# An audio network on one core: the token stage interleaved with the start of the first attention layer

## The chip, the cores and the metric

The kernel runs on one core of a Trainium2 chip. The metric is the device time of one execution in microseconds. Three runs of the kernel before took 1754.18, 1760.03 and 1760.44 us; the median is 1760.03 us.

## The reference, cut to what matters

32 clips of 20000 samples are turned into 125 tokens of 192 numbers each, and then pass two layers (attention and a feed-forward part each). The change is about the way from the samples to the first attention. In the reference this is:

```python
frames = x[:, idx]                        # 125 frames of 100 samples per clip
fft = jnp.fft.rfft(frames * window)       # 51 bins
power = fft.real ** 2 + fft.imag ** 2
mel = jnp.einsum('bnf,mf->bnm', power, mel_filters)        # 40 filters
out = (jnp.log(mel + 1e-06) @ dct.T) @ w_proj + b_proj     # h, 192 numbers per token
...
qkv = layernorm(h) @ w_qkv + b_qkv        # 12 heads of 64
attn = softmax(q @ k.T * 64 ** -0.5) * reattn_weights.sum((-1, -2))   # one factor per head
h = h + (attn @ v) @ w_out + b_out
```

Behind it come an attention with 12 heads of 16 with a mixture of 8 experts, and an attention with 6 heads with a last feed-forward part. Neither is touched. All arithmetic is in 32-bit floats.

## The kernel before, in words

Each engine has one instruction stream, written by hand; the streams meet at semaphores alone. A matmul of 32-bit floats is two MATMUL instructions with a weight load each, so a group of the profile counts two per matmul.

*Loads.* SP issues 14 DMAs in one go (L448 to L461): all constants (`cst`, 1087.5 KB), four small token weights (`melw`, `dct`, `wproj`, `dft`), the frames of all clips (1562.5 KB), bias rows, bias columns, `reat`, `anchor`, the weights `w0a`, `w0b` and `wo0` of the first attention, and the weights `w1` of the next layer. Two large loads for the last layer (L464, L465) wait for the first step of VectorE's setup.

*Setup.* VectorE first waits for rows, columns, `reat` and `anchor` (L1318 to L1320), makes anchor columns and the sums of the head weights (`s_set` 1), copies the product of `dct` and `wproj` out of PSUM into `combined` (`s_set` 2, L1331), takes the head factors, and multiplies `wo0` by them (`s_set` 3, L1335), for which `wo0` has to be there (`s_w0` 48, L1334). Only then does it come to the token stage. TensorE has its first spectrum behind `s_set` 2.

*Token stage* (TensorE L602 to L621, ScalarE L1121, VectorE L1340 to L1362). 8 groups of 4 clips, 500 frames a group. For a group: `spectra` (one matmul, 100 rows of weights, 500 columns moving), VectorE's `squares` (a copy out of PSUM and a product), the mel matmul (102 rows of weights, 500 columns), ScalarE's Ln, four matmuls of 40 rows of weights and 192 columns moving (one a clip), and VectorE's `token_rows`, which adds the bias into `hid`. There is one buffer each of spectrum, power and logmel. TensorE's order for group g is mel(g), spectra(g + 1), tokens(g), in a loop.

*First attention* (`first_layer`). It begins when all eight groups are in `hid`: TensorE waits for `s_set` 3, `s_hid` 8 and `s_w0` 48 (L1037 to L1039), VectorE in order behind `token_rows(7)`, GpSimd for `s_hid` 8 (L1877). VectorE measures mean and variance of group 0, GpSimd normalizes it (`deviations`, `normalized`), TensorE turns the rows of clip 0 (`rows_turned`), and then makes keys, queries and values. A clip has two halves of 6 heads each; s counts the halves. Before the loop over s TensorE does

```python
rows_turned(0); keys(0); queries(0); values(0)
rows_turned(1); keys(1); queries(1)
scores_of(0)
```

and the loop then runs for all 64 halves, with keys, queries and values made one or two halves ahead. `keys`, `queries` are 6 matmuls of 96 rows and 128 columns of weights with 125 columns moving; `values` is 2 with 384 moving.

*Filler matmuls.* At two later places (L869 and L1010) TensorE multiplies the identity with constants into a PSUM bank that nobody reads.

Of the kernel before, what the change touches and what calls it, by code (L numbers as in the profile page):

```python
# [20 lines left out]
ALU = mybir.AluOpType  # L21
ACT = mybir.ActivationFunctionType
# [18 lines left out]
TOKENS = CLIPS * T  # L41
REGION = TOKENS + 128
# [47 lines left out]
def constants():  # L90

    c = {}
    c["ident"] = np.eye(128)
    c["before"] = np.triu(np.ones((128, 128)), 1)
# [8 lines left out]
    c["pair"] = np.kron(np.eye(2), np.ones((64, 64)))  # L103
    c["tiny"] = np.full((128, 1), 1e-6)
    c["eps"] = np.full((128, NB), EPS_LN)
    c["half"] = np.full((128, 4), -0.5)
# [14 lines left out]
def build(nc, A, out):  # L121
    cols, ncols = const_columns()
    with ExitStack() as ctx:
# [31 lines left out]
        sums = sb("sums", [128, 2, 6])  # L155
        smallw = sb("smallw", [128, NB * D])
# [72 lines left out]

        frames = region3[0:FRAME, 0:TOKENS]  # L230
        spectrum = region3[0:2 * BINS, 5000:5000 + GT]
        power = region3[0:2 * BINS, 4000:4000 + GT]
        logmel = region3[0:MELS, 4500:4500 + GT]
# [44 lines left out]
        s_frames = sem("frames_loaded")  # L278
        s_w0 = sem("layer0_weights_loaded")
        s_cols = sem("columns_loaded")  # L280
# [10 lines left out]
        s_comb = sem("mfcc_projection_in_psum")  # L291
        s_hsum = sem("head_sums_in_psum")
        s_dft = sem("spectrum_in_psum")
# [153 lines left out]
        def _(sp):  # L447
            sp.dma_start(cst[:, :], A["consts"]).then_inc(s_const, 16)  # L448
            sp.dma_start(melw, A["melw"]).then_inc(s_tokw, 16)
# [3 lines left out]
            sp.dma_start(frames, A["frames"]).then_inc(s_frames, 16)  # L453
            sp.dma_start(rows[:, :], A["rows"].partition_broadcast(128)).then_inc(s_cols, 16)
# [134 lines left out]
        def _(pe):  # L589
# [1530 lines left out]
```

## Time and profile before

| | |
|---|---|
| the profiled execution | 1753.1 us |
| its span, first to last instruction | 1751.2 us |
| TensorE busy (weight loads apart) | 1653.5 us, 94% |
| VectorE, ScalarE, GpSimd busy | 839.3, 650.5, 385.5 us |
| share of the chain that ended last: TensorE | 84% |

Busy time of TensorE is modelled from pipelined matmuls, so a busy TensorE is not one at its peak; the distance from one matmul's start to the next is the better measure. The granted clock (PEclk) is 1.00 for 2.4 GHz and 0.50 for 1.2 GHz. It is drawn from recorded changes, the first of which is at 104.2 us; before it the column reads 1.00 for want of a record. Line numbers of instructions can be those of a helper: all matmuls have L591.

### The profile page before, as it was taken

To read this page: it belongs to the slowest core of one execution; us is meant where nothing else is said; L and a number is where in the kernel's file an instruction comes from. 1 tells how busy PE (TensorE), PEld (TensorE's weight loads), DVE (VectorE), ACT (ScalarE), POOL (GpSimd) and SP (SyncE) were. 2 spreads that over 40 slices of the span, in tenths; PEclk is the share of its full clock that TensorE was granted. 3 is DMA by queue.
4 is the path that set the end of the run, shared out by engine and by line. 5 is a ranking of instruction groups with operands and counts; after the bars stand their busy time and mean duration, and the time that the engine had idled before them with its cause. 6 is when DMAs were issued, how large, how long until landed. Compare 5 with 4: busy or idle time off the path is not lost.

```text
span 1751.2 us, 39959 instructions
## 1 busy us (share of the span) xinstructions
PE 1653.5 (94%) x15510; PEld 1363.5 (78%) x15511; DVE 839.3 (48%) x2254; ACT 650.5 (37%) x1860; POOL 385.5 (22%) x433
## 2 busy tenths in 40 slices
PE   3989999999999999999987999999978999989998
PEld 1468888888888788888856999999856777757676
DVE  1335555554555567777663222222226666633312
ACT  1245555555555444344411333332212333322221
POOL 0011110110111244666551000000144554101110
PEclk9999999999999999999998999999969999989997
DMA  9000000000000200010015445545430101000000
GB/s 284 0 1 1 1 1 1 1 1 1 1 2 1 103 9 2 26 30 22 20 45 168 174 168 179 172 170 179 150 112 20 37 22 35 1 13 17 25 18 4
DMA packets 51643, 97.14 MB, mean 55 GB/s; under 512 B 13763, under 2 KB 38000, under 8 KB 50448
## 3 DMA queue, kind: packets, MB, share of 16 engines
q1 hardware_dynamic: 39220, 82.77, 14.1%
q0 software_dynamic: 12288, 12.44, 2.6%
q8 instruction: 101, 1.65, 0.4%
q14 instruction: 34, 0.28, 0.0%
HBM read 78.01 MB, written 16.88 MB: 54 GB/s over the span
## 4 chain that ended last, share of the span: by engine, by line
PE 84%; issue 5%; POOL 4%; DVE 3%; DMA 2%; SPq 1%; ACT 1%; POOLq 0%; ACTq 0%; DVEq 0%
PE ps L591 76%; PE ps L690 3%; DMA region<-in_wo 1%; PE ps L547 1%; POOL rstd L1884 1%; DVE region L1540 1%; PE ps L798 1%; DVE stats L1371 1%; PE ps L845 1%; POOL region L1909 0%; PE ps L548 0%; PE ps L927 0%; POOL xn L1899 0%; PE ps L969 0%; PE ps L753 0%
## 5 line engine op out<-in xcount | busy, mean ns | idle before, releaser
L591 PE MATMUL ps<-region 32*125 32x125 f32 (+9 forms) x8848 | 785.9, 295 | 13.2 <-ACT region L1140 3.7
L591 PEld LDWEIGHTS ps<-region 32*125 32x125 f32 (+8 forms) x8848 | 679.3, 172 | 108.9 <-issue 63.0
L591 PE MATMUL ps<-xTa,region 96*128 96x125 f32 (+2 forms) x1120 | 269.4, 323 | 3.3 <-DVE region L1802 1.7
L591 PE MATMUL ps<-xTb,region 96*128 96x125 f32 (+2 forms) x1120 | 252.0, 308 | 0.0
L591 PEld LDWEIGHTS ps<-xTa,region 96*128 96x128 f32 (+1 forms) x1120 | 170.8, 190 | 54.2 <-issue 42.2
L591 PEld LDWEIGHTS ps<-xTb,region 96*128 96x128 f32 (+1 forms) x1120 | 175.5, 191 | 23.1 <-issue 23.1
L1883 POOL TENSOR_TENSOR rstd<-mv,cst 125x4 f32<-125x4 f32 x48 | 9.5, 197 | 762.9 <-DVE mv L1375 750.9
L1280 ACT ACTIVATE region<-ps 128x768 f32<-128x768 f32 x70 | 56.7, 810 | 224.9 <-PE ps L591 224.9
L1140 ACT ACTIVATE region<-ps,mneg 125x125 f32<-125x125 f32 x384 | 135.0, 384 | 5.7 <-DVE mneg L1421 5.7
L1147 ACT COPY region<-ps 125x375 f32<-125x375 f32 x128 | 54.2, 475 | 179.9 <-PE ps L690 179.9
L405 POOL TENSOR_TENSOR nudge<-cst 1x1 f32<-1x1 f32 x102 | 18.7, 183 | 461.0 <-DMA expert_rows<-region 333.3
L1694 DVE TENSOR_SCALAR region<-ps,colsm 64x128 f32<-64x128 f32 x72 | 28.9, 402 | 164.2 <-PE ps L548 164.2
L1413 DVE TENSOR_TENSOR region<-ps,rows 125x384 f32<-125x384 f32 x64 | 35.7, 557 | 123.4 <-PE ps L591 123.4
L1140 ACT ACTIVATION_READ_ACCUMULATOR region<-ps,mneg 125x1 f32 x384 | 86.6, 226 | 0.0
L1909 POOL DMA_INDIRECT region<-expert_rows,idy x64 | 78.3, 1223 | 19.1 <-issue 19.1
L591 PE MATMUL ps<-xTa,w_l 96*128 96x125 f32 x384 | 79.8, 290 | 1.8 <-ACT xTb L1171 1.8
L1131 ACT ACTIVATE region<-ps,colsm 128x125 f32<-128x125 f32 x192 | 56.1, 364 | 61.1 <-PE ps L591 61.0
L1427 DVE TENSOR_TENSOR region<-region,rsum 125x375 f32<-125x375 f32 x128 | 73.4, 573 | 4.4
L1298 ACT ACTIVATE region<-ps,region 128x500 f32<-128x500 f32 x48 | 32.5, 677 | 113.2 <-PE ps L591 113.2
L591 PE MATMUL ps<-xTb,w_l 96*128 96x125 f32 x384 | 74.3, 275 | 0.0
L591 PE MATMUL ps<-region,cst 125*32 125x125 f32 (+1 forms) x1664 | 72.3, 273 | 0.0
L591 PE MATMUL ps<-region,xTa 96*125 96x384 f32 (+1 forms) x192 | 72.3, 458 | 0.0
(224 smaller groups left out, 2288.1 us busy)
## 6 DMA issues: line engine op xcount, KB each, us to landing
region<-in_m SPq DMA_DIRECT2D x73, 576.0 KB, 3.7
region<-routed_rows SPq DMA_DIRECT2D x74, 96.0 KB, 2.8
expert_rows<-region SPq DMA_DIRECT2D x70, 96.0 KB, 2.2
region<-in_m SPq DMA_DIRECT2D x1, 4608.0 KB, 13.9
region<-in_a SPq DMA_DIRECT2D x1, 3840.0 KB, 18.7
region<-in_a SPq DMA_DIRECT2D x1, 2880.0 KB, 9.8
out<-region SPq DMA_DIRECT2D x8, 357.0 KB
region<-in_frames SPq DMA_DIRECT2D x1, 1562.5 KB
```

Source lines behind the costliest of these rows:

```text
L405: return nc.gpsimd.tensor_tensor(nudge[0:1, 1 + place:2 + place], const("half", 1)[:, 0:1], const("half", 1)[:, 0:1], ALU.add)
L591: return nc.tensor.matmul(o, lhsT, rhs, start=first, stop=last)
L690: last = nc.tensor.transpose(ps[0:T, 4 + k, m * T:(m + 1) * T], P0[0:T, s % 2, k, m, :], ident[0:T, 0:T])
L1131: last = nc.scalar.activation(QT0[:, s % 2, m, :], ps[:, fill_bank("q", s), m * T:(m + 1) * T], ACT.Identity, bias=column(BQ + 3 * (s % 2) ...
L1140: last = nc.scalar.activation(P0[0:T, s % 2, k, m, :], ps[0:T, k, m * T:(m + 1) * T], ACT.Exp, bias=mneg[0:T, s % 2, h:h + 1], scale=0.125 ...
L1147: nc.scalar.copy(PT0[0:T, k, :, :].rearrange("p m t -> p (m t)"), ps[0:T, 4 + k, 0:3 * T]).then_inc(c_tc, 1)
L1280: nc.scalar.activation(act1[:, par, :].rearrange("p (j x) -> p j x", j=FJ), ps[:, 0:FJ, 0:128], ACT.Gelu).then_inc(s_gel, 1)
L1298: nc.scalar.activation(actF[:, j, :], ps[:, j % 2, 0:GT], ACT.Gelu, bias=b1c[:, j:j + 1]).then_inc(s_fg, 1)
L1413: V.tensor_tensor(V0[0:T, s % 2, :], ps[0:T, fill_bank("v", s), 0:384], rows[0:T, c:c + 384], ALU.add).then_inc(c_ve, 1)
L1427: V.tensor_tensor(P0[0:T, s % 2, k, :, :], P0[0:T, s % 2, k, :, :], r.unsqueeze(2).to_broadcast([T, 3, T]), ALU.mult).then_inc(c_n, 1)
L1694: V.tensor_scalar(xsT[0:64, par, 128:256], ps[0:64, 6, 128:256], column(LN_T + 2, 1, 64), column(LN_T + 3, 1, 64), ALU.mult, ALU.add).then ...
L1909: G.indirect_dma_start(out=got[0:T, k, b, :], out_offset=None, in_=expert_out, in_offset=bass.IndirectOffsetOnAxis(ap=idy[0:T, k, b:b + 1] ...
```

## The change

The waits that kept the token stage and the first attention apart are taken out, and the start of the first attention is put into the order of the token stage, on each engine.

- Loads: the token weights come first, the frames in four pieces (groups 0, 1, 2 to 3, 4 to 7), each with a semaphore of its own; of the constants only the first 265 columns come early (`s_const`), the others behind the weights (`s_late`). The bias rows are split too (`s_brow`, and the rest in `s_cols`).
- TensorE begins with six matmuls of zeros by zeros (192 columns moving) into an unread bank, as soon as GpSimd has cleared `zeros`. The token stage is unrolled, with two buffers each of spectrum, power and logmel, two banks for spectra, and spectra two groups ahead. `rows_turned`, `keys`, `queries` and `values` of the first halves stand between the groups 4 to 7.
- VectorE does the setup (its seven operations unchanged) at group 5, measures group 0 at group 1, and scales `wo0` after the first maxima (`out_weights_scaled`); TensorE makes the head sums after `scores_of(0)`.
- ScalarE's Ln is unrolled, and a one-element Exp follows the last Ln.
- The places of frames, spectrum, power and logmel in SBUF move. GpSimd waits for bias rows at its first addition, and no longer for all groups.

```diff
+PIECES = [(0, 1), (1, 2), (2, 4), (4, GROUPS)]
...
-            sp.dma_start(cst[:, :], A["consts"]).then_inc(s_const, 16)
-            sp.dma_start(melw, A["melw"]).then_inc(s_tokw, 16)
+            early = cols["before"][0]
+            def frames_piece(k):
+                a, b = (GT * g for g in PIECES[k])
+                sp.dma_start(frames[:, a:b], A["frames"][:, a:b]).then_inc(s_frames[k], 16)
             sp.dma_start(dct, A["dct"]).then_inc(s_tokw, 16)
             sp.dma_start(wproj, A["wproj"]).then_inc(s_tokw, 16)
             sp.dma_start(dft, A["dft"]).then_inc(s_tokw, 16)
-            sp.dma_start(frames, A["frames"]).then_inc(s_frames, 16)
-            sp.dma_start(rows[:, :], A["rows"].partition_broadcast(128)).then_inc(s_cols, 16)
+            sp.dma_start(melw, A["melw"]).then_inc(s_tokw, 16)
+            frames_piece(0)
+            sp.dma_start(cst[:, 0:early], A["consts"][:, 0:early]).then_inc(s_const, 16)
+            frames_piece(1)
+            sp.dma_start(rows[:, 0:D], A["rows"][:, 0:D].partition_broadcast(128)).then_inc(s_brow, 16)
+            frames_piece(2)
+            frames_piece(3)
+            sp.dma_start(w0a, A["w0a"]).then_inc(s_w0, 16)
+            sp.dma_start(w0b, A["w0b"]).then_inc(s_w0, 16)
             sp.dma_start(colsm[:, 0:46], A["cols"]).then_inc(s_cols, 16)
             sp.dma_start(region1[:, 0:384], A["reat"]).then_inc(s_reat, 16)
             sp.dma_start(region1[:, 384:384 + 26], A["anchor"]).then_inc(s_anc, 16)
-            sp.dma_start(w0a, A["w0a"]).then_inc(s_w0, 16)
-            sp.dma_start(w0b, A["w0b"]).then_inc(s_w0, 16)
-            sp.dma_start(region2[:, 4608:5760], A["wo0"]).then_inc(s_w0, 16)
+            sp.dma_start(rows[:, D:2 * D + 768],
+                         A["rows"][:, D:2 * D + 768].partition_broadcast(128)).then_inc(s_cols, 16)
+            sp.dma_start(region2[:, 4608:5760], A["wo0"]).then_inc(s_wo, 16)
+            sp.dma_start(cst[:, early:ncols], A["consts"][:, early:ncols]).then_inc(s_late, 16)
             sp.dma_start(w_l1[:, :], A["w1"]).then_inc(s_w1, 16)
...
-            pe.wait_ge(s_const, 16)
+            pe.wait_ge(s_setp, 1)
+            for k in range(6):
+                mm(ps[:, 2, 0:D], zeros[:, 0:128], zeros[:, :])
             pe.wait_ge(s_tokw, 64)
-            mm(ps[0:MELS, 7, 0:D], dct, wproj).then_inc(s_comb, 1)
-            pe.wait_ge(s_set, 1)
-            mm(ps[:, 6, 0:6], const("pair"), column(HSC, 6)).then_inc(s_hsum, 1)
-            pe.wait_ge(s_set, 2)
-            pe.wait_ge(s_frames, 16)
             def spectra(g):
-                mm(ps[0:2 * BINS, 0, 0:GT], dft, frames[:, bass.ds(g * GT, GT)]).then_inc(s_dft, 1)
-            def tokens(g, more):
+                k = [i for i, (a, b) in enumerate(PIECES) if a <= g < b][0]
+                pe.wait_ge(s_frames[k], 16)
+                wait(pe, s_pow, g - 1)
+                mm(ps[0:2 * BINS, g % 2, 0:GT], dft, frames[:, g * GT:(g + 1) * GT]).then_inc(s_dft, 1)
+            def mel(g):
                 pe.wait_ge(s_pow, g + 1)
-                mm(ps[0:MELS, 1, 0:GT], melw, power).then_inc(s_mel, 1)
-                if more:
-                    spectra(g + 1)
+                wait(pe, s_log, g)
+                mm(ps[0:MELS, 6, 0:GT], melw, power[:, g % 2, :]).then_inc(s_mel, 1)
+            def tokens(g):
+                pe.wait_ge(s_combd, 1)
                 pe.wait_ge(s_log, g + 1)
                 wait(pe, s_hid, g)
                 for b in range(NB):
-                    last = mm(ps[0:T, 2 + b // 2, (b % 2) * D:(b % 2 + 1) * D],
-                              logmel[:, b * T:(b + 1) * T], combined)
+                    last = mm(ps[0:T, 4 + b // 2, (b % 2) * D:(b % 2 + 1) * D],
+                              logmel[:, g % 2, b * T:(b + 1) * T], combined)
                 last.then_inc(s_tok, 1)
-            spectra(0)
-            tokens(0, True)
-            with pe.Fori(1, GROUPS - 1) as g:
-                tokens(g, True)
-            tokens(GROUPS - 1, False)
+            def head_sums():
+                pe.wait_ge(s_set, 1)
+                mm(ps[:, 6, 0:6], const("pair"), column(HSC, 6)).then_inc(s_hsum, 1)
             def first_layer():
                 wo = wo0
                 taken = dict(k=c_ke, q=c_qe, v=c_ve)
+                mm(ps[0:MELS, 7, 0:D], dct, wproj).then_inc(s_comb, 1)
+                spectra(0)
+                spectra(1)
+                pe.wait_ge(s_const, 16)
                 def rows_turned(c):
+                    pe.wait_ge(s_combd, 1)
...
+                    if s == 0:
+                        pe.wait_ge(s_hsum_taken, 1)
...
+                    pe.wait_ge(s_set, 2)
...
-                rows_turned(0)
-                keys(0)
-                queries(0)
-                values(0)
-                rows_turned(1)
-                keys(1)
-                queries(1)
+                for g in range(GROUPS):
+                    mel(g)
+                    if g + 2 < GROUPS:
+                        spectra(g + 2)
+                    if g == 5:
+                        rows_turned(1)
+                    if g:
+                        tokens(g - 1)
+                    if g == 4:
+                        rows_turned(0)
+                    if g == 5:
+                        pe.wait_ge(s_w0, 32)
+                        keys(0)
+                        queries(0)
+                    if g == 6:
+                        values(0)
+                        keys(1)
+                    if g == 7:
+                        queries(1)
+                tokens(GROUPS - 1)
+                pe.wait_ge(s_pow, GROUPS)
                 scores_of(0)
+                pe.wait_ge(s_log, GROUPS)
+                head_sums()
...
-            pe.wait_ge(s_set, 3)
-            pe.wait_ge(s_hid, GROUPS)
-            pe.wait_ge(s_w0, 48)
...
-            with act.Fori(0, GROUPS) as g:
+            def log_of(g):
                 act.wait_ge(s_mel, g + 1)
-                nc.scalar.activation(logmel, ps[0:MELS, 1, 0:GT], ACT.Ln,
+                wait(act, s_tok, g - 1)
+                nc.scalar.activation(logmel[:, g % 2, :], ps[0:MELS, 6, 0:GT], ACT.Ln,
                                      bias=const("tiny", MELS)).then_inc(s_log, 1)
...
-                queries_taken(0)
+                for g in range(GROUPS):
+                    log_of(g)
+                    if g == 5:
+                        act.wait_ge(s_cols, 32)
+                        queries_taken(0)
+                nc.scalar.activation(nudge[0:1, 6:7], const("tiny", 1), ACT.Exp)
...
-            dve.wait_ge(s_cols, 32)
-            dve.wait_ge(s_reat, 16)
...
-            dve.wait_ge(s_comb, 1)
-            V.tensor_copy(combined, ps[0:MELS, 7, 0:D]).then_inc(s_set, 1)
-            dve.wait_ge(s_hsum, 1)
-            ch.after(V.tensor_copy(rsum[:, 0, :], ps[:, 6, 0:6]))
-            dve.wait_ge(s_w0, 48)
-            V.tensor_tensor(wo0, wo0, rsum[:, 0, :].unsqueeze(2).to_broadcast([128, 6, D]),
-                            ALU.mult).then_inc(s_set, 1)
...
+            def setup():
+                dve.wait_ge(s_cols, 32)
+                dve.wait_ge(s_reat, 16)
+                dve.wait_ge(s_anc, 16)
...
+            def out_weights_scaled():
+                dve.wait_ge(s_hsum, 1)
+                V.tensor_copy(hsum, ps[:, 6, 0:6]).then_inc(s_hsum_taken, 1)
+                dve.wait_ge(s_hsum_taken, 1)
+                dve.wait_ge(s_wo, 16)
+                V.tensor_tensor(wo0, wo0, hsum.unsqueeze(2).to_broadcast([128, 6, D]),
+                                ALU.mult).then_inc(s_set, 1)
+                dve.wait_ge(s_late, 16)
+                V.tensor_copy(run[:, :], const("region"))
             def squares(g):
                 dve.wait_ge(s_dft, g + 1)
-                ch.after(V.tensor_copy(spectrum, ps[0:2 * BINS, 0, 0:GT]))
-                V.tensor_tensor(power, spectrum, spectrum, ALU.mult).then_inc(s_pow, 1)
+                wait(dve, s_mel, g - 1)
+                wait(dve, s_pow, g - 1)
+                ch.after(V.tensor_copy(spectrum[:, g % 2, :], ps[0:2 * BINS, g % 2, 0:GT]))
+                V.tensor_tensor(power[:, g % 2, :], spectrum[:, g % 2, :], spectrum[:, g % 2, :], ALU.mult).then_inc(s_pow, 1)
             def token_rows(g):
                 dve.wait_ge(s_tok, g + 1)
                 for c in range(2):
-                    last = V.tensor_tensor(hid[0:T, bass.ds(g * NB + 2 * c, 2), :],
-                                           ps[0:T, 2 + c, 0:2 * D].rearrange("p (b d) -> p b d", b=2),
+                    last = V.tensor_tensor(hid[0:T, g * NB + 2 * c:g * NB + 2 * c + 2, :],
+                                           ps[0:T, 4 + c, 0:2 * D].rearrange("p (b d) -> p b d", b=2),
                                            rows[0:T, 0:D].unsqueeze(1).to_broadcast([T, 2, D]), ALU.add)
                 last.then_inc(s_hid, 1)
-            squares(0)
-            with dve.Fori(0, GROUPS - 1) as g:
-                ch.enter(g, 1)
-                squares(g + 1)
-                token_rows(g)
-                ch.leave(GROUPS - 1)
-            token_rows(GROUPS - 1)
...
-                measure(norm0(0), hid_of(0))
-                rows_taken(0)
-                keys_taken(0)
-                values_taken(0)
-                rows_taken(1)
-                keys_taken(1)
+                dve.wait_ge(s_comb, 1)
+                V.tensor_copy(combined, ps[0:MELS, 7, 0:D]).then_inc(s_combd, 1)
+                squares(0)
+                squares(1)
+                dve.wait_ge(s_brow, 16)
+                for g in range(GROUPS):
+                    if g + 2 < GROUPS:
+                        squares(g + 2)
+                    if g == 5:
+                        rows_taken(1)
+                    if g:
+                        token_rows(g - 1)
+                    if g == 1:
+                        dve.wait_ge(s_hid, 1)
+                        measure(norm0(0), hid_of(0))
+                    if g == 4:
+                        rows_taken(0)
+                    if g == 5:
+                        setup()
+                        keys_taken(0)
+                    if g == 6:
+                        values_taken(0)
+                        keys_taken(1)
+                token_rows(GROUPS - 1)
                 maxima(0)
+                out_weights_scaled()
...
-            dve.wait_ge(s_hid, GROUPS)
...
-            pool.wait_ge(s_cols, 32)
-            pool.wait_ge(s_hid, GROUPS)
...
+                pool.wait_ge(s_cols, 32)
```

## Rows read from the trace of the kernel before

**Rows 1.** Busy time by stretch: engines, PEclk, DMA share, GB/s.

```profile
0.00:32.37 32.37, 3.25 (x7) 1.06 (x8) 4.46 (x13) 1.28 (x1) 0.44 (x5) 1.00 0.96 264
32.37:84.11 51.74, 50.96 (x94) 23.89 (x94) 16.65 (x28) 14.36 (x15) 0.00 (x0) 1.00 0.18 75
...
91.70:105.45 13.75, 13.15 (x56) 11.27 (x56) 2.52 (x7) 0.88 (x3) 1.90 (x2) 1.00 0.01 2
```

**Rows 2.** Chain that ended last, start to 300 us: start, us, what.

```profile
5.99 23.49 DMA region<-in_wo
...
32.37 48.05 PE ps L591 x86
```

**Rows 3.** Timeline of one token group: start, us, engine, line, operation.

```profile
38.96 3.81 PE L591 MATMUL ps<-region,smallw 102*40 102x500 f32 x4
...
42.70 2.60 PE L591 MATMUL ps<-smallw,region 40*125 40x192 f32 x7
42.81 0.68 DVE L1344 COPY region<-ps 102x500 f32<-102x500 f32 x1 [2.59 <-PE ps L591]
...
45.55 3.81 PE L591 MATMUL ps<-region,smallw 102*40 102x500 f32 x4
45.78 1.02 DVE L1351 TENSOR_TENSOR hid<-ps,rows 125x384 f32 x2 [1.58 <-PE ps L591]
```

**Rows 4.** Timeline of the projections, 103.7 to 105.5 us.

```profile
103.74 0.63 PE L591 MATMUL ps<-xTa,region 96*128 96x125 f32 x2
...
104.69 0.39 PE L591 MATMUL ps<-xTb,region 96*128 96x125 f32 x2
...
104.91 0.39 PE L591 MATMUL ps<-xTa,region 96*128 96x125 f32 x2
...
105.45 0.92 PE L591 MATMUL ps<-region 64*125 64x125 f32 x12
```

**Rows 5.** Busy time by stretch, three stretches around changes of the clock.

```profile
104.30:110.00 5.70, 2.08 (x23) 1.77 (x21) 2.10 (x6) 4.34 (x16) 0.00 (x0) 1.00 0.00 0
...
899.50:902.90 3.40, 3.40 (x5) 1.35 (x4) 2.97 (x20) 0.00 (x0) 1.25 (x2) 0.50 0.00 0
903.00:906.00 3.00, 1.86 (x10) 0.81 (x8) 1.17 (x5) 1.11 (x2) 2.36 (x2) 0.99 0.10 25
```

**Rows 6.** Timeline of the filler matmuls of L869.

```profile
898.96 4.84 PE L591 MATMUL ps<-cst 128*128 128x512 f32 x6
```

**Rows 7.** Timeline of the last stage's matmuls of 500 columns.

```profile
1549.37 1.00 PE L591 MATMUL ps<-xTb,region 96*128 96x500 f32 x2
1550.21 1.00 PE L591 MATMUL ps<-xTa,region 96*128 96x500 f32 x2
```

**Rows 8.** Timeline of six matmuls of 192 columns and what follows.

```profile
130.51 2.12 PE L591 MATMUL ps<-region 128*125 128x192 f32 x12
132.47 0.81 PE L591 MATMUL ps<-region,xTa 96*125 96x384 f32 x2
```

**Rows 9.** Timeline of the start.

```profile
0.71 0.26 POOL L1874 MEMSET zeros<- 128x192 f32 x1 [0.29 <-POOLq L2111]
0.71 0.43 SPq L448 DMA_DIRECT2D cst<-in_consts  x1
```

**Rows 10.** DMA issues: count, KB each, us from issue to landing.

```profile
cst<-in_consts SPq DMA_DIRECT2D x1, 1087.5 KB, 5.1
...
region<-in_w0b SPq DMA_DIRECT2D x1, 864.0 KB, 22.3
...
routed_rows<-zeros SPq DMA_DIRECT2D x8, 96.0 KB, 2.4
```

**Rows 11.** Busy time in the loop over the halves.

```profile
120.00:300.00 180.00, 180.00 (x1521) 151.60 (x1520) 100.17 (x255) 99.01 (x429) 19.11 (x24) 1.00 0.01 1
```

**Rows 12.** Timeline of VectorE behind the first scores.

```profile
106.42 0.94 DVE L1419 TENSOR_REDUCE mx<-ps 125x6 f32<-125x750 f32 x1 [1.89 <-PE ps L591]
...
108.93 0.18 DVE L1426 RECIPROCAL rsum<-sums 125x3 f32<-125x3 f32 x1 [1.36 <-ACT region L1140]
```

More of the change, by code:

```diff
@@ L93, in constants @@
     c["ident"] = np.eye(128)
+    c["tiny"] = np.full((128, 1), 1e-6)
+    c["eps"] = np.full((128, NB), EPS_LN)
+    c["half"] = np.full((128, 4), -0.5)
+    c["pair"] = np.kron(np.eye(2), np.ones((64, 64)))
     c["before"] = np.triu(np.ones((128, 128)), 1)
@@ L102, in constants @@
     c["tile_e"] = np.tile(np.tile(e, TILES + LOADED), (128, 1))
[L103 to L106, printed above, removed]
     c["upper"] = np.tile(np.repeat([0.0, 1.0, 0.0], HD1), (128, 1))
@@ L228, in build @@
         ]
[L230 to L233, printed above, removed]
+        frames = region3[0:FRAME, 6100:6100 + TOKENS]
+        spectrum = region3[0:2 * BINS, 10100:10100 + 2 * GT].rearrange("p (b t) -> p b t", b=2)
+        power = region3[0:2 * BINS, 11100:11100 + 2 * GT].rearrange("p (b t) -> p b t", b=2)
+        logmel = region3[0:MELS, 12100:12100 + 2 * GT].rearrange("p (b t) -> p b t", b=2)
         melw = smallw[0:2 * BINS, 0:MELS]
@@ L277, in build @@
         s_tokw = sem("token_weights_loaded")
-        s_frames = sem("frames_loaded")
+        s_late = sem("other_consts_loaded")
+        s_frames = [sem(f"frames_loaded_{k}") for k in range(len(PIECES))]
+        s_brow = sem("token_bias_loaded")
         s_w0 = sem("layer0_weights_loaded")
+        s_wo = sem("layer0_out_weights_loaded")
         s_cols = sem("columns_loaded")
@@ L1315, in _ @@
             V = nc.vector
-            dve.wait_ge(s_cols, 32)
-            dve.wait_ge(s_reat, 16)
-            dve.wait_ge(s_anc, 16)
-            for t in range(2):
-                c = 384 + 13 * t
-                prod = region1[:, 424 + 8 * t:430 + 8 * t]
-                ch.after(V.tensor_tensor(prod, region1[:, c:c + 6], region1[:, c + 6:c + 12], ALU.mult))
-                ch.after(V.tensor_reduce(mx[:, 0, t:t + 1], prod, AX.X, ALU.add))
-                V.tensor_tensor(column(ANC + t), mx[:, 0, t:t + 1], region1[:, c + 12:c + 13], ALU.mult)
@@ L1328, in _ @@
-            V.tensor_reduce(column(HSC, 6), region1[:, 0:384].rearrange("p (j c) -> p j c", j=6),
-                            AX.X, ALU.add).then_inc(s_set, 1)
-            dve.wait_ge(s_comb, 1)
-            V.tensor_copy(combined, ps[0:MELS, 7, 0:D]).then_inc(s_set, 1)
-            dve.wait_ge(s_hsum, 1)
-            ch.after(V.tensor_copy(rsum[:, 0, :], ps[:, 6, 0:6]))
-            dve.wait_ge(s_w0, 48)
-            V.tensor_tensor(wo0, wo0, rsum[:, 0, :].unsqueeze(2).to_broadcast([128, 6, D]),
-                            ALU.mult).then_inc(s_set, 1)
@@ L1337, in _ @@
-            dve.wait_ge(s_const, 16)
-            V.tensor_copy(run[:, :], const("region"))
+            def setup():
+                dve.wait_ge(s_cols, 32)
+                dve.wait_ge(s_reat, 16)
+                dve.wait_ge(s_anc, 16)
+                for t in range(2):
+                    c = 384 + 13 * t
+                    prod = region1[:, 424 + 8 * t:430 + 8 * t]
+                    ch.after(V.tensor_tensor(prod, region1[:, c:c + 6], region1[:, c + 6:c + 12], ALU.mult))
+                    ch.after(V.tensor_reduce(mx[:, 0, t:t + 1], prod, AX.X, ALU.add))
+                    V.tensor_tensor(column(ANC + t), mx[:, 0, t:t + 1], region1[:, c + 12:c + 13], ALU.mult)
+                V.tensor_reduce(column(HSC, 6), region1[:, 0:384].rearrange("p (j c) -> p j c", j=6),
+                                AX.X, ALU.add).then_inc(s_set, 1)
```

6 lines of the change are left out of this document (5 added, 1 removed).

## The prediction

> **What bounds the kernel now.** The page's busy shares come first: TensorE is busy 94% of the span, and 84% of the chain that ended last is TensorE. That is an average over the kernel. The change touches only the stretch up to the first scores, at 105.45 us [rows 4]; the loop over the halves behind it is the same code, and TensorE is busy 180.00 of 180 us there at full clock [rows 11]. So the question is how far the start of that loop moves forward.
>
> The busy times by stretch divide the first 105 us. Up to 32.37 us TensorE works 3.25 us [rows 1]. The chain of waits says for what: the load of `wo0`, 23.49 us long, to 29.48 us [rows 2]. It is not an operand of the token stage; VectorE's scaling of `wo0` merely stands ahead of its first `squares` in the same stream. From 32.37 to 84.11 us runs the token stage, and TensorE alone is its chain [rows 1, 2]. The timeline of one group shows a period of 6.59 us (38.96 to 45.55): 3.74 us for mel and spectra, two matmuls of 500 columns, and 2.85 us for the four of 192 columns [rows 3]. VectorE has 0.68 + 0.68 + 1.02 = 2.4 us of work in it (I take the product to be as long as the copy). From 84.11 to 91.70 us TensorE has nothing, while group 0 is measured and normalized. The projections then take 13.75 us [rows 1].
>
> All this ran at the lower clock of 1.2 GHz, though the clock column reads 1.00: a pair of MATMULs of 125 columns is 0.63 us long at 103.74 us and 0.39 us at 104.69, with starts 0.22 us apart [rows 4]; a matmul of 500 columns is 0.84 us from start to start at full clock [rows 7], and in the token stage 3.74 / 2 = 1.87 us. TensorE was busy 50.96 of 51.74 us there [rows 1] and the clock did not rise.
>
> **The change, part by part.** I work out when `scores_of(0)` starts.
>
> *Loads.* The first frames are SP's fifth DMA. An issue takes 0.43 us [rows 9], so it goes out at about 2.5 us. It has 1562.5 / 8 = 195 KB. The nearest rows are 96 KB in 2.4 us and 1087.5 KB in 5.1 us [rows 10]; between them, near the lower, I take 2.7 us: frames at 5.2 us, from 4.9 to 7.6. The other pieces have to be there one by one, each at least 1.7 us later, and are covered by the spectra before. `zeros` is clear at 0.97 us [rows 9]; six matmuls of 192 columns take 0.327 us each at full clock (130.51 to 132.47, six of them [rows 8]), 0.65 at half, so they end at about 4.9. The product of `dct` and `wproj` has 192 columns too: 0.65. First spectra at 5.7 us.
>
> *TensorE's own work* from there to `scores_of(0)`, at full clock: 16 matmuls of 500 columns by 0.84 [rows 7] = 13.4; 32 of 192 columns by 0.327 [rows 8] = 10.5; keys and queries of two halves, 24 matmuls by 0.22 [rows 4] = 5.3; values, 2 of 384 columns, each twice 0.327, = 1.3; four transposes, at most 0.22 each, 0.6. Sum 31.1 us.
>
> *What is not hidden.* mel(0) waits for `squares(0)`: 0.68 + 0.68 us and two hand-overs, about 1.7 us behind spectra(0), of which spectra(1) covers 0.84. With the first Ln I take 1.2 us, from 0.5 to 3. Later groups have two buffers, and VectorE's 2.4 us stay under TensorE's 0.84 x 2 + 0.327 x 4 = 3.0 us. Setup, measure and copies, some 6 us more on VectorE, lie at the groups 1 and 4 to 6, where projections give TensorE longer groups; if that cover is gone, 3 to 5 us are late. GpSimd's normalizing, the 7.6 us hole of today, lies beside groups 2 and 3.
>
> *Weights.* `w0b` landed 22.3 us after its issue [rows 10], at about 28 us, behind constants and rows that now come later. Keys(0) want it after 14 matmuls of 500 columns and 20 of 192, at 5.7 + 1.2 + 11.8 + 6.5 = 25 us at full clock and later if the clock rises late. I cost it at nothing; as late as today it would cost 3.
>
> *The clock.* Two things may raise it early: the zeros, 128 rows by 128 columns without gaps, and the spectra and mel matmuls that now follow each other without the four token matmuls in between (spectra 0 and 1, mel 0, spectra 2, mel 1, spectra 3). The nearest row for the first is the filler, identity by constants: it starts at 898.96 us [rows 6], the stretch to 902.9 is at 0.50 and the next at 0.99 [rows 5], a rise after some 4 us. Against it stands the token stage itself, 50 us without a rise, and the projections, 11 us from 91.70 to 104.2 [rows 1, 4]. Once up, the clock stood 1.00 from 104.3 to 110 us with TensorE busy only 2.08 of 5.70 us [rows 5], so I expect it to last through the interleaved stage, where TensorE has little idle time. A rise at the zeros costs nothing here, one after the first dense matmuls (to about 13 us) costs half of 7 us; I take 2, from 0 to 3.7.
>
> The Trainium skill says of this in TensorE: Matmul & The Clock Gate, Part 1: The HAM clock gate, that sustained matmul activity is what releases the throttle. The token stage of today, busy almost all its 51.74 us at half clock, does not agree. By the rule alone the rise would be certain and the first rival below would have no chance; I leave it a fifth.
>
> *Sum.* 5.7 + 31.1 + 1.2 + 2 = 40.0 us for `scores_of(0)`, against 105.45: 65.4 us gained. Back comes the scaling of `wo0`, now between the maxima (106.42 + 0.94) and the first reciprocal (108.93), where ScalarE's exponentials leave 1.6 us [rows 12]: a product of 1152 columns, by the 0.68 us for 500 columns [rows 3] 1.6 us, and two small copies, 2 us in all, so 0.5 late, from 0 to 2. ScalarE's table loads, GpSimd's wait and the 32 waits added before `out_projected` cost nothing: they lie beside a TensorE that always has work queued [rows 11]; at most 2 us. SP's two large loads go out later, for the last layer only. 1753.1 - 65.4 + 0.5 = 1688 us for an execution like the profiled one. That one is 6.9 us below the median of the runs shown and 1.1 below the lowest of them; I add 4 and forecast **1692 us**, with 1682 to 1702 for this case alone.
>
> **The rivals.**
>
> *The clock stays low up to the scores.* Then a group takes between 6.59 us, as today [rows 3], and 5.97 without gaps (twice 0.84 x 2 + 0.327 x 4): 52.7 or 47.8 for eight; the projections, twice 7.2, 14.4. With 5.7 and 1.2 the scores start at 69 to 74 us: 31 to 36 gained, 1717 to 1722 for the profiled execution plus 4, so about 1722. For it: the 50 us, and that zeros toggle nothing, which no row shows. Against it: the filler, whose constants are mostly zeros too. Chance 0.21.
>
> *It rises with the projections at group 5.* Halfway between the two: 1707. Chance 0.08.
>
> *The interleaving fails.* VectorE's stream holds the setup's waits for loads in the middle; if streams wait for each other there, a group keeps its 6.59 us and only the early start counts: 32.37 - 5.7 = 26.7 us, 1726 and with the 4 added 1730. Against it: VectorE's 2.4 us a group. Chance 0.03.
>
> *Slower than before.* Today the projections bring the clock up just before the scores [rows 4]. If in the new order nothing does, and the loop over halves runs on at 1.2 GHz, each us of its work costs one more, since TensorE is never idle there [rows 11]. With the 31 us gained at half clock the balance is at 31 us of the loop's work; at 60 us it would be 1753 + 60 - 31 + 4 = 1786. Against it: [rows 5, 6], dense matmuls have brought the clock up within some 4 us. Chance 0.04, half of it up to the balance, half beyond.
>
> **How the numbers follow.** Forecast 0.64, low clock 0.21, late rise 0.08, failed interleaving 0.03, loop at low clock 0.04. The range is 1682 to 1726: it holds the first three but for the tails of the forecast (0.08) and of the low clock (0.04), so about 0.81. Half a per cent, 8.8 us, is what a measurement can tell from no change. All but the last case are beyond it: faster 0.96, and 0.02 each for the same and slower.
>
> **What would show it.** Right: first spectra at 5 to 8 us; starts of mel and spectra 0.84 to 0.87 us apart from some 13 us on, a recorded rise of the clock before that; groups 3.0 to 3.5 us apart; 64x125 scores at 38 to 46 us; the loop's period unchanged. Wrong: starts 1.7 to 1.9 us apart at 30 us (the low clock), TensorE idle ahead of keys(0) behind `w0b` (loads), VectorE without a gap through groups 4 to 6 (its order), or first scores before 36 us. A different time with the scores at 40 us would mean that the later stages had changed, which I give no term.

## The result and the profile after

The changed kernel took 1731.51 us (median of four executions, 1728.1 to 1732.88); the kernel before took 1757.11 us beside it. The ratio is 0.9853, with a 95% interval from 0.9822 to 0.9884. So it is faster by some 26 us, where 65 were forecast, and 5.5 us above the range. The profiled execution took 1731.46 us: 21.6 less than that of before. Ratios here and below leave out executions more than 1.5% above the fastest of their kernel.

What moved can be read at three points of the same work. The first scores start at 74.31 us instead of 105.45 [rows 4]: 31.1 us gained, while the prediction had 65.4. The third turning of rows in the loop over the halves starts at 99.58 instead of 123.64: 24.1 us. The end comes 21.6 us earlier. So most of the miss lies ahead of the scores, 7.1 us are lost again right behind them, and 2.4 later.

The busy times by stretch of the kernel after answer to [rows 1]; the columns are the stretch, its length, the busy time of PE, PEld, DVE, ACT and POOL with their counts, PEclk, DMA share and GB/s.

```profile
0.00:13.35 13.35, 7.40 (x20) 4.30 (x21) 2.97 (x5) 1.96 (x2) 0.44 (x5) 0.91 0.71 164
13.35:21.87 8.52, 8.52 (x15) 3.47 (x15) 2.71 (x4) 0.67 (x1) 0.00 (x0) 0.50 1.02 212
21.87:55.00 33.13, 33.13 (x78) 18.19 (x78) 15.79 (x40) 2.89 (x5) 6.70 (x8) 0.50 0.36 123
55.00:74.31 19.31, 19.31 (x55) 13.70 (x55) 3.15 (x6) 4.38 (x10) 0.00 (x0) 0.50 0.53 229
74.31:96.40 22.09, 19.05 (x98) 16.10 (x98) 9.59 (x21) 7.71 (x34) 0.00 (x0) 0.50 0.00 1
96.40:110.00 13.60, 13.60 (x112) 11.27 (x113) 7.42 (x26) 7.37 (x34) 1.91 (x4) 1.00 0.00 1
...
4.20:11.00 6.80, 4.21 (x12) 1.11 (x10) 2.97 (x5) 1.42 (x2) 0.00 (x0) 1.00 0.88 202
```

TensorE has no idle time from 13.35 to 74.31 us, so the interleaving did what it says. But the granted clock is 0.50 all that time, and up to 96.4 us. It had been at 1.00 from 4.20 to 11.00 us. The timeline of the start says what happened around the fall:

```profile
1.02 3.78 PE L611 MATMUL ps<-zeros 128*128 128x192 f32 x12 [1.02 <-POOL zeros L1936]
...
5.82 1.09 PE L611 MATMUL ps<-region,smallw 100*102 100x500 f32 x2 [0.58 <-DMA region<-in_frames]
...
7.10 1.09 PE L611 MATMUL ps<-region,smallw 100*102 100x500 f32 x2 [0.19 <-DMA region<-in_frames]
...
8.48 1.00 PE L611 MATMUL ps<-region,smallw 102*40 102x500 f32 x2 [0.30 <-DVE region L1397]
...
13.35 5.74 PE L611 MATMUL ps<-region,smallw 100*102 100x500 f32 x6 [3.86 <-DMA region<-in_frames]
```

The clock rose at 4.20 us, when TensorE had done nothing but the zeros, and spectra(0) and spectra(1) take 1.09 us each. From 9.48 to 13.35 us TensorE waits for the frames of groups 2 and 3, and in that wait the clock falls. The chain of waits has the load, and then TensorE alone:

```profile
3.84 9.47 DMA region<-in_frames
13.31 0.04 issue
13.35 28.35 PE ps L611 x50
```

From there a token group has the same period as before [rows 3], 6.58 us (21.87 to 28.45 in the timeline). Here is one group, and the points of comparison from the same view:

```profile
21.87 3.81 PE L611 MATMUL ps<-region,smallw 102*40 102x500 f32 x4
...
25.61 2.92 PE L611 MATMUL ps<-smallw,region 40*125 40x192 f32 x8
...
26.27 1.46 POOL L1959 TENSOR_TENSOR xn<-hid,mv 125x768 f32<-125x768 f32 x1
26.43 1.84 DVE L1397 TENSOR_TENSOR region<-region 102x500 f32<-102x500 f32 x1
...
28.45 1.89 PE L611 MATMUL ps<-region,smallw 102*40 102x500 f32 x2
...
74.31 0.57 PE L611 MATMUL ps<-region 64*125 64x125 f32 x1
...
99.58 0.27 PE L659 MATMUL ps<-cst,xn 125*96 125x125 f32 x1
```

The theory from this (A): TensorE idled for the frames, the clock fell, and the token stage does not bring it back. The rivals: (B) this stage can't hold the full clock whatever precedes it; (C) VectorE's order binds the groups, so that the clock costs little.

### The profile page after: what moved, and what is told of

It is laid out like the page before. It is cut to its first block, busy times and chain, and to the rows that moved or that the text cites. A ratio compares the mean times of both kernels' runs of the same rounds, so it can differ in the third digit from the quotient of the medians.

```text
span 1729.6 us, 39979 instructions
## 1 busy us (share of the span) xinstructions
PE 1667.6 (96%) x15522; PEld 1376.6 (80%) x15523; DVE 841.0 (49%) x2254; ACT 642.0 (37%) x1854; POOL 385.9 (22%) x433
## 4 chain that ended last, share of the span: by engine, by line
PE 88%; POOL 4%; DVE 3%; issue 2%; DMA 1%; ACT 1%; SPq 0%; POOLq 0%; ACTq 0%; DVEq 0%
PE ps L611 80%; PE ps L715 3%; PE ps L567 1%; POOL rstd L1944 1%; DVE region L1603 1%; DMA region<-in_frames 1%; PE ps L842 1%; PE ps L889 1%; POOL routed_rows L1991 1%; PE ps L1101 1%; POOL region L1969 0%; PE ps L971 0%; PE ps L568 0%; PE ps L1013 0%; DVE stats L1415 0%
```

## The experiments

Executions of one kernel differ here by up to 40 us. In the profiled ones the early rise of the clock came and held, came and was lost, or did not come; so all the times of a kernel are given where that decides. The mean clock, which is on record for every execution, does not tell a clock that held from one that never rose early, since it counts as 1.00 ahead of the first recorded change. One that rose and fell it does show: 0.946 to 0.950 in the four executions of the changed kernel, against 0.963 to 0.973 in the profiled ones that held.

**The frames first.** The broadcast of the token bias, small packets that ran beside the frames, goes behind the last piece; VectorE waits for it at its first use.

```diff
-            sp.dma_start(rows[:, 0:D], A["rows"][:, 0:D].partition_broadcast(128)).then_inc(s_brow, 16)
             frames_piece(2)
             frames_piece(3)
+            sp.dma_start(rows[:, 0:D], ...).then_inc(s_brow, 16)
```

> The changed kernel with the token bias loaded behind all four pieces of the frames, and its wait moved to the first use. Theory A: the clock, raised by the zeros at 4.2 us, fell at 11.0 us because TensorE stood idle from 9.3 to 13.4 us for the frames of group 2; with them there by 9 to 10 us it stays up through the token stage, the first scores start at 40 to 48 us instead of 74, and the time is 1695 to 1708 us. Theory B: the token stage's own matmuls can't hold the clock (50 us at half clock before the change), so it falls in any case by some 15 us: 3 to 4 us gained, 1725 to 1730. Theory C: the clock stays, but VectorE's order keeps the groups 5 us and more apart: scores at 55 to 60 us, 1712 to 1718.

1722.36 (profiled), 1702.77, 1693.89 and 1692.08 us; the ratio of the other three is 0.9664 [0.9628, 0.97]. The profiled execution is one that lost the clock: up at 5.4 us, down at 12.2, scores at 71.33. Its timeline still has a wait:

```profile
11.26 2.90 PE L611 MATMUL ps<-region,smallw 100*102 100x500 f32 x4 [1.90 <-DMA region<-in_frames]
```

The other three were some 20 to 30 us shorter. That fits A; their clock is not on a trace, but its mean is 0.966 to 0.972, against 0.952 in the profiled one.

**No zeros at the start.** The six matmuls of zeros are left out.

> The changed kernel without the six matmuls of zeros. If the zeros raised the clock: no rise at 4.2 us, the first spectra and mel (5.8 to 9.3 us) at half clock, which lies in front of the same wait for frames, so the time moves by less than 2 us from the changed kernel (1730 to 1734), and all that is lost later at half clock is the same. If something else raised it, the rise at some 4 us is still there.

1732.91 and 1723.69 us: ratio 0.9846 [0.9805, 0.9888], as with them. The profiled one is the first; its clock first rose at 83.8 us. The zeros of the change bought nothing: what they raised was lost 7 us later. The mean clock of the second, 0.953 against 0.967, has some 50 us more at half speed, so an early rise that was lost may be in it without zeros too; no trace shows it.

**A bridge of zeros over the wait.** Behind mel(0), where TensorE would wait for frames:

```diff
                     mel(g)
+                    if g == 0:
+                        for k in range(14):
+                            mm(ps[:, 2, 0:D], zeros[:, 0:128], zeros[:, :])
```

> The changed kernel with 14 matmuls of zeros ahead of spectra(2), where TensorE waits for frames (4 us). Theory A: the clock does not fall at 11 us, the token stage runs at full clock, first scores at 42 to 48 us, time 1697 to 1708. Theory B: it falls one or two groups later, first scores at 68 to 74 us, 1725 to 1732. Theory C: clock up, VectorE's order binds, 1712 to 1718.

1709.72 (profiled), 1699.78, 1695.31, 1699.42 and 1699.7 us: ratio 0.9675 [0.965, 0.97]. The clock was up from 16.3 to 53.9 us. A stretch of it:

```profile
16.00:36.00 20.00, 19.82 (x73) 10.29 (x73) 13.63 (x30) 3.36 (x5) 6.63 (x8) 1.00 0.80 225
```

The timeline of its token groups:

```profile
21.56 1.56 PE L611 MATMUL ps<-smallw,region 40*125 40x192 f32 x8
23.05 2.05 PE L611 MATMUL ps<-region,smallw 102*40 102x500 f32 x4
25.03 1.56 PE L611 MATMUL ps<-smallw,region 40*125 40x192 f32 x8
26.52 2.05 PE L611 MATMUL ps<-region,smallw 102*40 102x500 f32 x4
...
50.93 0.37 PE L611 MATMUL ps<-region 64*125 64x125 f32 x1
```

A group takes 3.47 us instead of 6.58, and the scores start 23.4 us earlier than in the changed kernel, although TensorE's added work delays the first groups. B falls: here the stage holds the clock once it is up. C falls: VectorE is not what set 6.58 us.

**The same in the kernel before.** 16 matmuls of zeros behind spectra(0), into a bank that is free then; nothing else.

> The kernel before, with 16 matmuls of zeros behind its first spectrum, in the time in which TensorE waits for VectorE (24.9 to 32.4 us). Theory A: the clock is up when the token stage begins and stays, its groups come 3.3 to 3.8 us apart instead of 6.59, the stage takes 27 to 30 us instead of 51.7; the hole for the normalizing lets the clock fall again, so the projections stay at half: 1757 less 22 to 24, that is 1733 to 1736, as much as the whole change gained. Theory B: the clock falls within the first groups: 1752 to 1757.

1747.25 (profiled), 1741.28, 1740.19 and 1734.17 us: ratio 0.9905 [0.9875, 0.9934]. The old order, too, runs its groups in 3.53 us at full clock:

```profile
31.91 2.05 PE L591 MATMUL ps<-region,smallw 102*40 102x500 f32 x4 [0.23 <-DVE region L1348]
33.88 1.56 PE L591 MATMUL ps<-smallw,region 40*125 40x192 f32 x8
35.44 2.05 PE L591 MATMUL ps<-region,smallw 102*40 102x500 f32 x4
...
58.44 2.92 PE L591 MATMUL ps<-smallw,region 40*125 40x192 f32 x8 [0.76 <-ACT region L1126]
...
81.42 0.81 PE L591 MATMUL ps<-region 64*125 64x125 f32 x10
```

The scores start 24.0 us earlier than in [rows 4], but the profiled execution ends only 5.9 us below that of before: its clock is low from 58.4 to 78.9 us, over the hole for the normalizing and most of the projections, and again from 85.7 to 102.8, in the start of the loop, and later stretches differ. The fall at 58.4 us came at the end of a wait of 0.76 us for ScalarE, ahead of the last group's token matmuls; no run isolates why it came there.

**Zeros behind the first scores.** In the changed kernel, five matmuls of zeros where TensorE waits for ScalarE's first exponentials.

> The changed kernel with five matmuls of zeros behind the head sums, where TensorE waits some 3 us for the first exponentials. It prices the loop's start at half clock, which in the changed kernel lasted from the scores at 74.3 us to 96.4 us. Theory A (each us of that work costs one more half): the clock rises at 80 to 85 us, 6 to 8 us gained, 1722 to 1726. Rival: the start of the loop is set by VectorE and ScalarE, so an earlier rise gives under 2 us, 1729 to 1733.

1733.8 (profiled), 1720.4, 1693.43 and 1720.65 us, too far apart for a ratio. In the profiled execution no early rise was recorded, the first was at 81.5 us, and the scores started at 74.18. Since the split frames below have their first rise at 81.5 too, without these zeros, the run says nothing for or against them: inconclusive.

**The weights behind the frames.** SP waits for the last piece of frames before it issues `w0a`.

> The changed kernel, in which SP waits for all frames before it issues the weights and what follows. If the weights' packets hold the frames up: group 2's frames are there by 9.5 us (13.35 before), the wait shrinks to under 1 us and the clock holds, 1695 to 1710. If it is the broadcast of the token bias ahead of them: they come at 11 us or later, the clock falls as before, 1725 to 1733. Weights land some 6 us later than before, still ahead of keys(0).

1735.97 (profiled), 1730.6, 1723.65 and 1731.58 us: ratio 0.9834 [0.9776, 0.9892], no gain over the change alone. The wait is halved, as with the frames first, and in the profiled execution the clock falls all the same, at 11.8 us:

```profile
11.04 3.07 PE L612 MATMUL ps<-region,smallw 100*102 100x500 f32 x4 [1.82 <-DMA region<-in_frames]
```

So the weights hold the frames up in part, and moving them alone is not enough.

**The frames in parts of 96 and 4 rows**, beside the frames first.

```diff
-                sp.dma_start(frames[:, a:b], A["frames"][:, a:b]).then_inc(s_frames[k], 16)
+                sp.dma_start(frames[0:96, a:b], A["frames"][0:96, a:b]).then_inc(s_frames[k], 16)
+                sp.dma_start(frames[96:FRAME, a:b], A["frames"][96:FRAME, a:b]).then_inc(s_frames[k], 16)
```

> As e1 (frames ahead of the token bias), and each piece of the frames in two DMAs, of 96 and of 4 partitions, in place of one of 100. If a DMA of 100 partitions is slow because it is spread over few of the 16 DMA engines: pieces 2 and 3 land earlier, group 2's spectra start at 9.3 to 9.8 us without a wait (11.3 in e1's profile), the clock holds in all executions, 1690 to 1697, with executions within 10 us of each other. If not: the wait for group 2 is as in e1, 1 to 2 us, and some executions still take 1715 to 1725.

1723.59 (profiled), 1701.1, 1694.49, 1701.88 and 1694.33 us; the ratio of the other four is 0.9666 [0.961, 0.9723], as without the split. In the profiled execution spectra 0 to 3 ran without a wait for frames, but no early rise was recorded at all. So there is a second cause: six zeros do not always raise the clock. At half clock the frames are also needed later, so TensorE's wait does not tell whether the split made them faster. The packets do: a row of the piece for groups 2 and 3 is a packet of 4000 bytes, a size that no other load at the start has, and the last of them ended at 7.71 us. In all three profiles with the split it is 7.71 to 9.09 us, in the two with the frames first and whole 9.86 and 10.35, with the weights behind 10.11, and in the six with the order of the change 11.25 to 12.42. With the split, no packet of the weights (9216 bytes) had started by then. So the split made the frames faster, though the times do not show a gain from it.

**Three together.** Frames first, six zeros ahead of spectra(2), eight behind the head sums.

> e1 with six matmuls of zeros ahead of spectra(2) and eight behind the head sums: the clock is up from the start to the loop. First scores at 41 to 45 us, the rise behind them no later than the loop's first 10 us: 1683 to 1692, below e1 and e3, with executions within 12 us of each other. If the later stages set the spread, it stays at 15 us and more and the median at 1690 to 1698.

1692.97 (profiled), 1715.59, 1699.1 and 1699.01 us: ratio 0.9697 [0.9625, 0.9769]. In the profiled execution the clock rose at 13.3 us and stayed up to 836 us; scores at 46.69. The median, 1699.05, is above the 1683 to 1692 expected, and the scores are later than 41 to 45. One execution of the four was still 16 to 23 us longer; its clock is not on a trace, but its mean is 0.958, against 0.967 to 0.973 in the others.

**All of it with 12 zeros at the start**, and **12 zeros at the start with split frames alone**:

```diff
-            for k in range(6):
+            for k in range(12):
                 mm(ps[:, 2, 0:D], zeros[:, 0:128], zeros[:, :])
```

> Frames first and in parts of 96 and 4 partitions, 12 zeros matmuls at the start instead of 6, 6 ahead of spectra(2), 8 behind the head sums. A (idle TensorE and an uncertain first rise cost the clock): the spectra follow the zeros without a wait for frames, the clock is up before 16 us in every execution, first scores at 46 to 48 us, the median 1690 to 1700 with no execution above 1710. Rival D (the late stages lose the clock whatever the token stage does): first scores the same, but executions spread from 1692 to 1720 as in the combined kernel.

> The kernel with split frames, with 12 zeros matmuls at the start instead of 6 and no others. A with a chance in the first rise: 12 of them last until about 7 us at half clock, run straight into the spectra and raise the clock in most executions: median 1692 to 1702, first scores at 46 to 48 us. If the number of zeros says nothing for the rise, about as many executions as with six (one of five) stay at half clock in the token stage and take 1720 to 1725.

All: 1697.08 to 1702.86 us in six executions, ratio 0.9683 [0.966, 0.9707]. The 12 zeros without the other bursts: 1692.78 to 1701.71 us in six, median 1696.49, ratio 0.9668 [0.9642, 0.9694], the best of the kernels by its median; the intervals of the two overlap. No execution of the twelve is above 1703 us, and both profiled ones held the early clock. The timeline of the second kernel:

```profile
1.02 6.92 PE L612 MATMUL ps<-zeros 128*128 128x192 f32 x24 [1.02 <-POOL zeros L1938]
7.87 0.51 PE L612 MATMUL ps<-smallw 13*40 13x192 f32 x2
8.31 1.92 PE L612 MATMUL ps<-region,smallw 100*102 100x500 f32 x4
10.97 2.02 PE L612 MATMUL ps<-region,smallw 102*40 102x500 f32 x4 [0.74 <-DVE region L1398]
14.17 2.02 PE L612 MATMUL ps<-region,smallw 102*40 102x500 f32 x4 [1.18 <-ACT region L1168]
...
17.61 2.05 PE L612 MATMUL ps<-region,smallw 102*40 102x500 f32 x4
19.59 1.56 PE L612 MATMUL ps<-smallw,region 40*125 40x192 f32 x8
21.08 2.05 PE L612 MATMUL ps<-region,smallw 102*40 102x500 f32 x4
...
45.56 0.37 PE L612 MATMUL ps<-region 64*125 64x125 f32 x1
```

No matmul waits for frames, and the stretches show one fall, of 6.8 us:

```profile
6.60:47.60 41.00, 38.24 (x176) 22.45 (x175) 25.76 (x58) 9.90 (x17) 6.63 (x8) 1.00 0.83 270
47.60:54.40 6.80, 3.88 (x23) 3.69 (x24) 4.49 (x11) 3.33 (x16) 0.00 (x0) 0.50 0.20 80
```

It lies where TensorE waits 3.5 us for the first exponentials. With the eight zeros there, in the kernel with all, it is gone (the clock stays up from 6.8 us to 836), yet that kernel is not faster; what its bursts cost is not measured apart. D, that late stages lose what the token stage gains, is not borne out by either.

**Only the number of zeros**, the loads as in the change: 12 and 24 instead of 6.

> The changed kernel, its order of loads untouched, with 12 zeros matmuls at the start instead of 6; they end at about 7.9 us. The second piece of frames is there at about 13.3 us, spectra 0 and 1 end at about 10, so TensorE idles some 3 us. A (idle time lets the clock fall): it falls during that wait or right behind it, first scores at 71 to 75 us, 1718 to 1732. Rival (the number of zeros alone decides, the wait does nothing): the clock holds, first scores at 48 to 51 us, 1697 to 1705.

> The changed kernel, its order of loads untouched, with 24 zeros matmuls at the start; at full clock from some 4 to 7 us on they end at about 11.5 to 13, and spectra 0 and 1 then last until the second piece of frames is there at about 13.3 us. A: no idle time, so the clock holds through the token stage though the frames come as late as before; first scores at 48 to 52 us, 1697 to 1706. Rival (late frames themselves cost the time): first scores not before 71 us, 1720 or more.

With 12: 1707.45 (profiled), 1702.71, 1726.04 and 1724.38 us, ratio 0.9777 [0.9706, 0.9848]: by their times two of each kind, and by their mean clocks too (0.963 and 0.965; 0.952 and 0.953, as where the clock rose and fell). The profiled one held the clock, over a shorter wait, from 5.0 us to 49.4, with the scores at 44.86; A had expected it to fall in every execution, so as a rule for any wait A is too strong.

```profile
10.18 1.00 PE L611 MATMUL ps<-region,smallw 102*40 102x500 f32 x2 [0.74 <-DVE region L1397]
12.16 3.23 PE L611 MATMUL ps<-region,smallw 100*102 100x500 f32 x6 [0.98 <-DMA region<-in_frames]
```

With 24: 1712.16 (profiled), 1705.6, 1703.89 and 1706.58 us, ratio 0.9707 [0.968, 0.9733]. The zeros run until the frames are there, the clock is up from 5.9 to 53.7 us, and every execution is at least 15.9 us shorter than the shortest of the changed kernel:

```profile
5.90:53.70 47.80, 42.47 (x202) 26.68 (x201) 28.23 (x64) 11.96 (x29) 6.64 (x8) 1.00 0.77 248
```

```profile
1.02 10.45 PE L611 MATMUL ps<-zeros 128*128 128x192 f32 x48 [1.02 <-POOL zeros L1936]
...
11.84 1.92 PE L611 MATMUL ps<-region,smallw 100*102 100x500 f32 x4
14.50 2.02 PE L611 MATMUL ps<-region,smallw 102*40 102x500 f32 x4 [0.74 <-DVE region L1397]
...
49.02 0.37 PE L611 MATMUL ps<-region 64*125 64x125 f32 x1
```

The first spectra start 6 us later than in the change and the first scores 25.3 us earlier. So late frames themselves cost little; what cost the time is the clock that was lost when TensorE idled for them.

## Why the prediction was wrong

**The step that failed** is the sentence on the clock: "so I expect it to last through the interleaved stage". It rested on a step under the loads that failed as well: "The other pieces have to be there one by one, each at least 1.7 us later, and are covered by the spectra before." The piece for groups 2 and 3 landed at 13.31 us; TensorE was out of other work at 9.48. I had worked out the first piece alone, and left out the loads that are issued behind a piece. The DMA issues of the kernel after have the sizes, and the time from issue to landing where the view gives one:

```profile
cst<-in_consts SPq DMA_DIRECT2D x1, 955.0 KB, 22.8
region<-in_w0a SPq DMA_DIRECT2D x1, 864.0 KB, 15.5
...
region<-in_frames SPq DMA_DIRECT2D x1, 390.6 KB
...
cst<-in_consts SPq DMA_DIRECT2D x1, 132.5 KB, 3.3
...
rows<-in_rows SPq DMA_DIRECT2D x1, 96.0 KB, 6.6
```

Issued up to the piece of 390.6 KB were 1077 KB (small weights 68, frames 195 + 195 + 391, the early constants 132.5, the bias 96), or 1.10 MB. As an estimate, at the 264 GB/s of [rows 1] these take 4.2 us from the first issue's end at 1.1, so to 5.3 us: by their own bytes the pieces were covered with 4 us to spare. But loads issued behind the piece moved at the same time. By the packets of the trace, the first of the weights (9216 bytes) started at 5.87 us and the first of this piece (4000 bytes) at 6.21; when the last of this piece ended, at 12.34, 336 KB of the frames behind it and 342 KB of the weights had been moved too. All loads together ran at 164 GB/s up to 13.35 us. In the profiled executions the wait shrank to 1.90 us with the token bias behind the frames and to 1.82 with the weights behind them; with the bias behind and the frames in two parts there was none.

**The evidence for "once up" was cut too short.** [Rows 5] show 1.00 to 110 us with TensorE little busy. The busy times by stretch of the kernel before, read on, show the fall right behind it:

```profile
104.30:111.20 6.90, 3.20 (x37) 2.80 (x36) 2.96 (x8) 4.34 (x16) 0.00 (x0) 1.00 0.00 0
111.20:114.60 3.40, 3.40 (x18) 3.40 (x17) 0.95 (x2) 2.65 (x13) 0.00 (x0) 0.51 0.00 0
```

TensorE had waited there for the first exponentials, and at 111.2 the clock fell, as it fell at 11.0 us in the wait for frames. A stretch cut off inside the wait does not show what the wait does to the clock. The Trainium skill has a case like it in TensorE: Matmul & The Clock Gate, Part 1: The HAM clock gate, under its heading on oscillation: matmuls with a wait for a DMA between short stretches of work fall back to the throttled clock. The trace agrees (3.86 us of waiting, then 0.50). I had weighed only the page's rule on the rise.

**The first rival is what happened**, at 0.21: scores at 69 to 74 us, measured 74.31; a group between 5.97 and 6.59, measured 6.58. Its 1722 missed by 9.5 because I let the clock come up at the scores; it came up at 96.4. Of that, the 7.1 us between the scores and the third turning of rows are a small form of the rival for "slower than before": the loop ran at 1.2 GHz for 22.09 us, with TensorE busy 19.05 of them. That rival priced this, but only in a case of its own; the two go together. Of the 2.4 us later, the clock's record has 10.2 us more at half speed behind 120 us than before; that is enough for it, but no run isolates it.

**What was right.** First spectra at 5.82 (5.7 said); zeros done at 4.80 (4.9). `w0b` was in time, 22.2 us after its issue as in [rows 10], with no wait for it on TensorE. The interleaving: no idle time from 13.35 to 74.31. Beside 1.0 us for the clearing of `zeros`, the frames and the 3.0 us for the first exponentials, TensorE waited for VectorE for 0.3 us in the first 110 us, so its setup, measuring and scaling were covered.

**Terms mis-sized.** In the kernel with 12 zeros and split frames, where the clock held, the time from the first spectra to the scores is 45.56 - 8.31 = 37.25 us; I had 31.1 + 1.2 = 32.3. Mel and spectra of a group start 1.98 us before its token matmuls (17.61 to 19.59), 0.99 a matmul instead of 0.84; the four token matmuls take 1.49 (19.59 to 21.08), 0.37 each instead of 0.327. That is 16 x 0.15 + 32 x 0.045 = 3.8 us. The waits are 0.74 + 1.18 + 0.25 = 2.2 instead of 1.2. Together 4.8 of the 4.95. The last stage's and the values' rows were not this stage's, whose half-clock row (1.87, against twice 0.84 = 1.68) already showed the part that does not shrink. With the clock held the forecast of 1692 would have been near: 1696.49 measured, with the spectra 2.6 us later.

**Open.** How short a wait the clock outlasts: it fell with waits for frames of 3.86, 1.90 and 1.82 us and held with one of 0.98, but in the kernel before with zeros it fell with one of 0.76 for ScalarE. Why six zeros raise the clock at all only in some executions: at 4.2 us in the changed kernel, 5.4 with the frames first, 5.0 with the weights behind, and not in four other profiled executions. And which of the later stretches at half clock make up the spread from 1692 to 1703 among executions that held it.

## What to carry to other kernels

Follow each wait that a reordering creates up to the next change of the clock: here 3.86 us of waiting for a load cost some 30 us, since the stage that followed did not bring the clock up again though it left TensorE no idle time for 61 us. When a load is cut into pieces, ask for each piece which loads issued behind it can move at the same time. Where a stage runs at half clock in the profile, price the change at both clocks through to the stage in which it rises, and take the durations from that stage's own rows. Matmuls that nobody reads, 24 at the start in place of six, kept up until the operands are nearly there, were worth as much (0.9853 to 0.9707) as the change of order itself.

## What the runs showed of the hardware

In most profiles the token stage kept the clock that it was given: TensorE was busy 33.13 of 33.13 us at 0.50 in the changed kernel (21.87 to 55.00), and 38.24 of 41.00 us at 1.00 with 12 zeros. It does not always: in the kernel before with zeros the clock fell in the last group. Matmuls of zeros by zeros can bring the rise: in the changed kernel (4.2 us), with 12 zeros (6.6) and with 24 (5.9) it came while TensorE had done nothing else, so the values do not have to change.

Loads that SP issued one after the other did not move one after the other: in the changed kernel a packet of the weights started at 5.87 us, ahead of the first of the frames issued before them, at 6.21. Cutting 100 rows into 96 and 4 brought the last packet of the frames of groups 2 and 3 from 9.86 and 10.35 us to 7.71 to 9.09.

VectorE's product of two operands of 102 x 500 took 1.84 us instead of 0.68 while GpSimd's subtraction of 1.46 us ran: that one ends at 27.73 us, the product at 28.27, as if it had begun when GpSimd ended (27.73 + 0.68 = 28.41). The Trainium skill says in SBUF — State Buffer, SBUF: two separate sides, that an operation of VectorE with two operands in SBUF and one of GpSimd that reads SBUF exclude each other; the row agrees, within 0.14 us. At half clock TensorE did not wait for it; with 12 zeros, at full clock, such a product (1.89 us) was followed by a wait of 0.25 us.
